# Eight transfers of x on two queues, and statistics that wait row block by row block

**Profiler page.** The page is one execution under the profiler, slowest core; times in us unless marked ns, Lnnn a source line. Parts: engine busy times, 40 slices in busy tenths (PEclk is TensorE's granted clock), DMA queues, the critical chain, the costliest instruction groups (busy, mean ns, idle before and its releaser), DMA issues.

```text
span 574.1 us, 10644 instructions
## 1 busy us (share of the span) xinstructions
PE 464.8 (81%) x3130; PEld 363.7 (63%) x3131; DVE 342.2 (60%) x512; ACT 210.0 (37%) x252; POOL 154.2 (27%) x177
## 2 busy tenths in 40 slices
PE   0786896999998999994289999999999999997100
PEld 0563555878765555873168888888888887785100
DVE  3939767684784777887766776662566637431010
ACT  0766553211115555433055444541444525221110
POOL 1538045000001222000212444353343433322321
PEclk9798988999999999995589999999999999998755
DMA  8950002000000000476267898985479867853645
GB/s 276 393 216 1 1 0 115 33 2 1 1 1 1 2 2 2 174 248 202 74 239 231 230 311 264 303 279 160 106 235 315 278 176 219 260 132 107 156 67 164
DMA packets 34500, 85.77 MB, mean 149 GB/s; under 512 B 4928, under 2 KB 4928, under 8 KB 34432
## 3 DMA queue, kind: packets, MB, share of 16 engines
q1 hardware_dynamic: 26608, 71.11, 35.1%
q0 software_dynamic: 5152, 12.06, 10.7%
q10 hardware_dynamic: 2704, 2.12, 1.4%
HBM read 74.54 MB, written 12.85 MB: 152 GB/s over the span
## 4 chain that ended last, share of the span: by engine, by line
PE 65%; DVE 15%; ACT 8%; DMA 5%; issue 4%; POOL 0%; POOLq 0%; PEldq 0%; SPq 0%; DVEq 0%; ACTq 0%
PE bank L1584 19%; PE head_banks L1610 18%; ACT probsT L724 5%; DVE neg_max L1011 4%; PE head_banks L1411 3%; PE head_banks L1437 3%; PE bank L1397 3%; PE head_banks L1629 3%; PE bank L1386 3%; PE bank L1306 2%; PE bank L1508 2%; DMA x_res<-in_x_dram 2%; DMA x_gath<-x_rows,gather_at 2%; DMA sum_rows<-y_sb,add_at 2%; PE head_banks L1558 2%
## 5 line engine op out<-in xcount | busy, mean ns | idle before, releaser
L1036 DVE TENSOR_TENSOR w_lo<-w_raw,w_hi 128x2048 f32 (+1 forms) x32 | 72.5, 2289 | 15.6 <-ACT w_hi L735 15.6
L1584 PE MATMUL bank<-w_hi,xT_hi 128*128 (+1 forms) x152 | 61.8, 407 | 4.1 <-issue 2.6
L1610 PE MATMUL head_banks<-w_hi,hT_hi 128*128 x152 | 61.7, 406 | 3.8 <-DVE hT_lo L1198 3.8
L767 ACT ACTIVATE y_sb<-y_sb,score_col 128x512 f32<-128x512 f32 x23 | 16.6, 723 | 129.8 <-DVE y_sb L1209 129.8
L735 ACT ACTIVATE w_hi<-w_raw 128x2048 f32 (+1 forms) x32 | 60.5, 1912 | 6.8 <-DMA w_raw<-in_L_ffn_W_dram 3.9
L1610 PE MATMUL head_banks<-w_hi,hT_lo 128*128 x152 | 60.1, 396 | 0.0
L1584 PE MATMUL bank<-w_lo,xT_hi 128*128 (+1 forms) x152 | 60.0, 395 | 0.0
L1610 PE MATMUL head_banks<-w_lo,hT_hi 128*128 x152 | 59.8, 393 | 0.0
L1209 DVE TENSOR_TENSOR y_sb<-head_banks,b_row 128x512 f32<-128x512 f32 x23 | 15.9, 692 | 59.5 <-PE head_banks L1610 40.8
L1011 DVE TENSOR_REDUCE neg_max<-head_banks 128x8 f32<-128x2048 f32 x16 | 36.7, 2292 | 20.1 <-PE head_banks L1411 20.1
L1584 PE MATMUL bank<-w_hi,xT_lo 128*128 (+1 forms) x152 | 47.4, 393 | 0.0
(11 more groups left out here) (265 smaller groups left out, 977.5 us busy)
## 6 DMA issues: line engine op xcount, KB each, us to landing
w_raw<-in_L_ffn_W_dram SPq DMA_DIRECT2D x34, 1024.0 KB, 5.8
b_row<-in_L_ffn_b_dram SPq DMA_DIRECT2D x23, 512.0 KB, 5.2
b_row<-in_L_ffn_b_dram SPq DMA_DIRECT2D x23, 256.0 KB, 4.3
ctx_sb<-in_ctx_dram SPq DMA_DIRECT2D x2, 2048.0 KB, 19.2
wq_raw<-in_L_attn_w_qkv_dram SPq DMA_DIRECT2D x4, 768.0 KB, 18.3
sum_rows<-x_res SPq DMA_DIRECT2D x9, 256.0 KB, 4.6
x_res<-in_x_dram SPq DMA_DIRECT2D x2, 1024.0 KB, 9.1
x_rows<-x SPq DMA_DIRECT2D x8, 256.0 KB, 3.0
```

Source lines behind the costliest of these rows:

```text
L1036: dve.tensor_tensor(w_lo[:, bass.ds(base + q * QCOLS, QCOLS)], w_raw[:, q % 2, :], w_hi[:, bass.ds(base + q * QCOLS, QCOLS)].bitcast(F32), ...
L1584: last = pe.matmul(banks[a], x_part[:, k, :], w[:, bass.ds(s + k * H + a * 512, 512)], start=(k == 0 and x_part is xT_hi and w is w_hi), s ...
L1610: last = pe.matmul(banks[4], h_part[:, k, :], w[:, bass.ds(s + DC * H + k * D, D)], start=(k == 0 and h_part is hT_hi and w is w_hi), stop ...
```

**Old kernel.**

| what | value |
| --- | --- |
| median of three runs | 579.07 us |
| profiled execution: time, span | 575.85 us, 574.1 us |
| TensorE matmul busy | 464.8 us (81%) |
| VectorE busy | 342.2 us (60%) |
| ScalarE busy | 210.0 us (37%) |
| GpSimd busy | 154.2 us (27%) |
| mean granted clock of TensorE | 0.923 of full speed |
| chain that ended last, by engine | PE 65%, DVE 15%, ACT 8%, DMA 5%, issue 4% |

**Task.**

```python
x = x + xattn(layernorm(x), ctx, lens, W_in, b_in, g_res, g_init)
x = x + local_attention(layernorm(x), w_qkv, b_qkv, w_out, b_out)     # 16 heads, windows of 256
x = x + moe(layernorm(x), Wg, W1, b1, W2, b2)                         # 8 experts, best 2 of each row

def xattn(embeds, patch_embeds, patch_lens, W_in, b_in, g_res, g_init):
    h = rmsnorm(embeds, g_res) @ W_in.T + b_in
    h_patch = rmsnorm(patch_embeds, g_init)
    ...                                  # a decaying scan over h_patch, read at the count of boundaries
    return depool_out + h
```

**Patch.** SP first issues blocks 0, 2, 4 and 6 of x, each of 256 KB, and then W_in and the rest as before. ACT issues the lengths, blocks 1, 3, 5 and 7 of x, and then its small loads, with g_res moved ahead of b_in and g_init. Each block of x has a semaphore of its own, and the statistics of a block wait for that one.

```diff
-        x_loaded, h_used = [sem("x_loaded0"), sem("x_loaded1")], sem("h_used")
+        x_loaded, h_used = [sem(f"x_loaded{i}") for i in range(NT)], sem("h_used")
...
-            lens_v = lens_in.rearrange("b (p j) -> p b j", p=P)
-            sp.dma_start(lens_i[:], lens_v).then_inc(lens_loaded, 16)
-            for b in range(B):
-                sp.dma_start(x_res[:, b * LT:(b + 1) * LT, :], x_rows[:, b * LT:(b + 1) * LT, :]).then_inc(x_loaded[b], 16)
+            for i in range(0, NT, 2):
+                sp.dma_start(x_res[:, i, :], x_rows[:, i, :]).then_inc(x_loaded[i], 16)
...
         def _(act):
+            act.dma_start(lens_i[:], lens_in.rearrange("b (p j) -> p b j", p=P)).then_inc(lens_loaded, 16)
+            for i in range(1, NT, 2):
+                act.dma_start(x_res[:, i, :], x_rows[:, i, :]).then_inc(x_loaded[i], 16)
+            act.dma_start(g_res_col[:], g_res.rearrange("(k p) -> p k", p=P), allow_slow_non_contiguous=True).then_inc(rows_loaded, 16)
             act.dma_start(b_in_row[:], b_in.partition_broadcast(P)).then_inc(rows_loaded, 16)
             act.dma_start(g_init_row[:], g_init[0:D].partition_broadcast(P)).then_inc(rows_loaded, 16)
-            act.dma_start(g_res_col[:], g_res.rearrange("(k p) -> p k", p=P), allow_slow_non_contiguous=True).then_inc(rows_loaded, 16)
...
             for i in range(NT):
-                if i % LT == 0:
-                    dve.wait_ge(x_loaded[i // LT], 16)
+                dve.wait_ge(x_loaded[i], 16)
                 own.step(dve.bn_stats(bn[:, i, :], x_res[:, i, :]))
```

**Forecast.** The prediction took the chain from x to the first projection, the first 24 us, as deciding: 2.5 to 3 us saved on statistics, outweighed by later root and rows, about 2 us later in sum; 580.8 us, range 575.6 to 584.6.

**Outcome.** Run time went up by 1.1%.

The kernel after takes 583.91 us, the median of six runs (581.2 to 584.66), against 576.66 us for the kernel before in its six runs (575.03 to 579.89). The ratio on record, estimated from the runs and not the quotient of the two medians (which lie 7.25 us apart), is 1.0106, with a 95% interval of 1.0072 to 1.014: slower by about 6 us.

What follows compares the result with a forecast made beforehand.

Steps and rivals of the forecast that it cites:

- ScalarE's queue of transfers would eat the gain and more: Before the first projection: five transfers ahead on ScalarE's queue delay root and rows while statistics wait; sum about 2 us later.
- slower by over 0.5%: Whole kernel: outcome of a time more than 0.5% longer than before, given chance 0.36.
- a time within 0.5%: Whole kernel: outcome of a time within 0.5% of before, given chance 0.44.
- The gain of waiting block by block: Statistics of x: only the last tile's stand behind the last landing; with x landing earlier, 2.5 to 3 us saved.
- the prediction's two terms: Statistics of x: 1.9 us saved by waiting per 128 rows, and x landing perhaps 0.5 to 1 us earlier.
- the last issue at 16 to 17 us: ScalarE's transfer issues before the square root: the last estimated at 16 to 17 us, against 10.82 before.
- the root, forecast at about 18: ScalarE's square root, behind the last issue and the table load: about 18 us instead of 15.53.
- The rows' landing, estimated at 17 to 20 us: Scaling of w_in waits for g_res, b_in and g_init; these rows were estimated to land at 17 to 20 us.
- A shift of the first projection reaching the end nearly whole: First projection matmul, at 23.84 us before: engines behind it work in turn, so its shift reaches the end nearly whole.

**Why the prediction was right, and one term too small.**

The prediction was 580.8 us with a range of 575.6 to 584.6, about 2 us above the 579.07 then known for the kernel before, and 583.91 lies in it. It said that ScalarE's queue of transfers would eat the gain and more, because ScalarE's square root stands behind the issues; that was right. The net loss was about 6 us.

That the time lies in the range is in part luck. The kernel before came out at 576.66 us in its six runs; the measured ratio, 1.0106, on the 579.07 that the range was built on would be 585.2, above its upper end. And the outcome that came, slower by over 0.5%, had been given a chance of 0.36, less than the 0.44 for a time within 0.5%.

**The gain of waiting block by block.** With each block's statistics waiting for that block alone, they were expected 2.5 to 3 us earlier (the prediction's two terms add up to 2.4 to 2.9). The variances were in fact ready 3.5 us earlier (written from 11.78, before from 15.32). Nothing used them for 10.6 us.

**The main cause: the issue of the last small loads.** ScalarE issues all its loads before the first square root, in program order. With the lengths and 1 MB of x ahead on its queue, the issue of w_gate took 9.79 us and that of b_v 5.27, where before they took 4.49 and 2.61; the last issue ended at 21.21 instead of 10.82. The root, which needs only VectorE's variances, started at 22.54 instead of 15.53, the first projection at 29.82 instead of 23.84, and the attention 5.3 us later. With only the four last loads moved to SP, the root started at 12.21, the attention at the old place, and the loss fell from 1.06% to 0.37% (interval 0.07 to 0.67). With only the lengths and half of x put ahead on ScalarE's queue, in one transfer and with the old waits, the kernel took 586.95 us, 1.43% more than before. This both gives the loss without the rest of the change and removes it within the change.

**The step that failed: "the last issue at 16 to 17 us".** It was the right term and 4 to 5 us too small; the root, forecast at about 18, came at 22.54. The figure is about the old end of the issues, 10.82, and 6 us for the 1 MB of x put ahead. The landings show two parts of what it lacks. The three rows b_in, g_init and g_res stood ahead of the last loads already before; the last of them landed at 10.75 then (1.75 + 9.0) and at 18.8 now, so what was put ahead moved them by 8.1 us and not by 6. And between that landing and the end of the last issue lie 2.4 us now, against 0.1 before; the prediction had nothing for this. The new order of the rows explains little of it: with the rows put ahead of x the last issue still ended at 19.58, 1.6 us sooner. With only the lengths and half of x ahead of the rows in their old order, the last of the rows landed at 22.5 and the last issue ended at 22.72. Why the issues end where they do was not run by itself and stays open.

**The rows' landing, estimated at 17 to 20 us.** The scaling of W_in waits for all three rows. The estimate was right, with 18.8, but it was not what held the chain. With the rows put ahead of x they landed by 10.0, and the kernel was still 0.95% slower. It was the next wait in line: once the last four loads were issued by SP, the scaling of W_in waited for the last row until 18.58, and so the earlier statistics still gained nothing.

**A shift of the first projection reaching the end nearly whole.** As far as the experts it did: 5.98 us at the first projection, 5.3 at the attention, 5.2 at the experts. The 0.7 us between the first two came back in the first twelve products of the projection, which took 4.59 us instead of 5.29. In the profiled pair the final store is 8.8 us later (573.8 against 565.0). The 3.6 us more arise among the experts, where ScalarE's idle time for weight transfers was 9.2 us against 3.9. Single executions cannot place them: with x in eight transfers on SP alone this idle time was 9.6 us, in an execution of 584.05 us of a kernel that by its ten runs is as fast as before. The profiled execution of before was quicker than its median by 0.8 us and that of after slower by 0.7, so part of these 3.6 us is the choice of executions.

A small rest is open. In all four kernels with the lengths and half of x on ScalarE's queue the runs lie somewhat further above the kernel before than the attention's start was late: about 6.1 us against 5.3 in the changed kernel, 2.1 against nothing with the last four loads on SP, 5.5 against 4.2 with the rows first, 8.3 against 6.9 with half of x alone. With eight transfers on SP alone neither differs from the kernel before. Each of these times is uncertain by 1.7 to 2.0 us, so that only the 2.1 us stand out, and barely; no run says what makes them.

**What to carry to other kernels.**

Do not let an engine that computes issue a long list of transfers before its first instruction of the chain. Here single issues took up to 12.05 us, and the arithmetic stood behind them although nothing that it needed was missing. Before a large transfer is put on such a queue, look at the lengths of the issues that follow it, not only at when its own data land, and give loads that are needed late to an engine with nothing to do. When the first wait is taken away, ask which stands next; here it was the rows, and in the variant with eight transfers on SP the landing of W_in.

**What the runs showed of the hardware.**

In the first 30 us one issue took from under 0.5 to 12.05 us, for the same kind of instruction. That of w_gate, 16 KB, took 1.39, 4.49, 6.86, 9.79 and 12.05 us on ScalarE's queue, the longest with the whole half of x in one transfer ahead of it, and 9.31 us on SP's queue behind w_qkv. So on either engine an issue can hold the engine many times as long as another.

What sets the length was not separated. The 1.39 and the 4.49 us were measured, in one execution each, with the same issues ahead on ScalarE's queue; what differed were SP's transfers of x, eight against two. So what stands ahead on the own queue does not seem to set it alone. And in every run w_gate stood right behind b_qk, a column of 1,024 single values, which was never moved by itself: the bytes of x ahead, the many small pieces ahead and the other queue's traffic all remain possible. How deep a queue may get was not measured.

The Trainium skill, on the page "DMA: Bandwidth & Descriptors", section "Issuing engines are not separate DMA queues", says that transfers begun on different engines run on the same 16 DMA engines, and that more issuing engines only save the issuing time, which is usually small beside the transfer. The traces are in line with the first: from 1 to 37 us, while these loads arrive, the transfers moved 352 GB/s before and 352 after, although x came on two queues; only while x itself came in, from 2 to 12 us, was it more, 341 against 310. They differ on the second: three issues took 15.7 us of ScalarE's time (9.79 + 5.27 + 0.64), more than x needed to arrive (its last block was there by 10.4).

TensorE's clock gave a little back in this pair of executions. The table of windows (engines' busy us and counts, granted clock, DMA share, GB/s) over the first twelve projection products reads, for the kernel before:

```profile
23.84:29.14 5.30, 5.29 (x15) 3.85 (x16) 5.30 (x3) 5.03 (x10) 5.30 (x3) 0.53 1.04 396
```

and for the kernel after:

```profile
16.00:27.00 11.00, 0.00 (x0) 0.00 (x0) 4.05 (x10) 4.57 (x8) 0.00 (x0) 0.66 1.07 382
27.00:29.82 2.82, 1.97 (x8) 1.59 (x9) 2.81 (x6) 2.32 (x5) 2.52 (x3) 0.50 1.03 401
29.82:34.41 4.59, 4.59 (x15) 3.42 (x16) 4.59 (x3) 4.41 (x9) 4.59 (x2) 0.63 1.02 400
```

In both, the products begin at the lower of the two levels (1.2 GHz, 0.50 of full speed) and end at the upper. In the kernel after, TensorE did nothing from 16 to 27 us, and the clock was down from 27.00 on. It was down for a smaller part of the twelve products than before (mean 0.63 against 0.53), and they took 4.59 us instead of 5.29.
